# A decoder layer: both LayerNorm candidates beside the ranks, the first q band from rearranged weights, v in the head, the last experts summed on VectorE

### What is the reference?

```python
rw = einsum('bld,d->bl', x, router_w[0]) + router_b[0]
topk_value, topk_index = top_k(rw, 128)
output = zeros; output[b, topk_index] = x[b, l - 1 - topk_index]
x = layernorm(x + output)
q, k, v = tgt @ Wq + bq, src @ Wk + bk, src @ Wv + bv      # per head
weights = softmax(q k^T / sqrt(8));  x = layernorm(x + (weights v) @ Wo + bo)
shared = (silu(x @ Wg_s.T) * (x @ Wu_s.T)) @ Wd_s.T
probs = sigmoid(x @ Wr.T + rb); cw = probs where among the two best, else 0
x = layernorm(x + shared + sum over e of cw[e] * expert_e(x))
```

### What does the change do?

Batch 0's first LayerNorm gets the statistics of both candidates, the plain row and the row plus its mirror image, in front of the ranks; GpSimd takes the power for both, and after the ranks VectorE picks one by `kept`. The first band of q comes from one matmul with weights that are already copied into band order (`wq_band`, and `bq_band` for the bias), then a ScalarE copy and one VectorE pass that takes the high half off the rows of the low half. v of both batches is projected in the head, into the first score buffer, instead of in steps 2 and 4; the ones in `v_aug` are written by ScalarE instead of GpSimd. Ranks, residual and statistics of batch 1 and `q_lo` of batch 0 move from the head behind the first maxima on VectorE; two more k selections and one more q selection move into the steps. At the end VectorE adds the last expert but one too, and the last expert's second half of rows has a bank of its own. The low selection matrices become one tile. The order of split, copy and router in batch 0 changes, and so does the order of the three partial products of each expert (hi hi, lo hi, hi lo).

```diff
-SIDE = {0: (("k0", 3), ("q0", 2)), 1: (("k1", 0), ("q0", 3)), 2: (("v", 0), ("k1", 1)), 3: (("k1", 2),), 4: (("x1T", 1), ("v", 1)),
-        5: (("q1", 0), ("k1", 3)), E_LAG: (("q1s", 0), ("q1s", 1))}
+SIDE = {0: (("k0", 1),), 1: (("k0", 2), ("q0", 1)), 2: (("k1", 0), ("q0", 2)), 3: (("k0", 3), ("q0", 3)), 4: (("k1", 1),),
+        5: (("x1T", 1), ("k1", 2)), 6: (("q1", 0), ("k1", 3)), 8: (("q1s", 0),), 9: (("q1s", 1),)}
         k_bank = (ring[1][:, 0, :], ring[1][:, 1, :])
-        k_sel_bank = (ring[0][:, 0, :], ring[0][:, 1, :], o_bank[:, :])
-        q0_sel_bank = (e_bank[0], e_bank[2])
-        rank_bank = (e_bank[0], e_bank[1])
-        x1T_bank, q_bank = e_bank[2], e_bank[0]
+        v_bank = (ring[0][:, 0, :], ring[0][:, 1, :])
+        rank_bank = (e_bank[0], o_bank)
+        x1T_bank, q_first, q_bank = e_bank[2], e_bank[0][:, 0:T], e_bank[1][:, 0:T]
         def slot_bank(item):
-            return e_bank[SLOT_OF[item] % E_BANKS]
+            return e_bank[(SLOT_OF[item] + 2) % E_BANKS]
+        def rows_of(f, t):
+            bank = e_bank[2] if (f, t) == (B * FFNS - 1, TT - 1) else down_bank[f % 2]
+            return bank[:, D * t:D * (t + 1)]
+            load("row", row_sb[:, :], row_router.to_broadcast([P, D + 1]))
             load("x0", x_sb[:, 0:TT, :], x_rows[:, 0:TT, :])
-            load("row", row_sb[:, :], row_router.to_broadcast([P, D + 1]))
...
+            pool.wait_ge(var_ready, 1)
+            nc.gpsimd.tensor_tensor(var_eps_2[:, :, :], var_eps_2[:, :, :], neg_half[:, :].unsqueeze(1).to_broadcast([P, 2, TT]),
+                                    ALU.pow).then_inc(rstd_2_ready, 1)
+            pool.wait_ge(x1_ready, 1)
+                if f == B * FFNS - 2:
+                    continue
...
+            def v_ones(b):
+                act.wait_ge(v_zero, b + 1)
+                for a in range(2):
+                    nc.scalar.copy(v_aug[:, b, :, 8 * a:8 * a + 8, 16 + DH * a:16 + DH * (a + 1)],
+                                   all_one[:, 0:H // 2 * DH].rearrange("p (h k) -> p h k", k=DH).unsqueeze(1).to_broadcast(
+                                       [P, SC, H // 2, DH]))
+            def first_band_weights():
+                act.wait_ge(ld["wq"], 16)
+                act.wait_ge(band_zero, 2)
+                act.wait_ge(ident_ready, 1)
+                nc.scalar.copy(wq_band[:, :, 0:3, :], wq_sb.rearrange("p (k h) -> p h k", h=H)[:, 0:4, :].unsqueeze(2).to_broadcast(
+                    [P, 4, 3, DH])).then_inc(q_first_ready, 1)
+                nc.scalar.activation(bq_band[:, :, 0:3, :], ident[:, :].rearrange("p (k h) -> p h k", h=H)[:, 0:4, :].unsqueeze(
+                    2).to_broadcast([P, 4, 3, DH]), ACT.Copy, scale=bq_sb).then_inc(q_first_ready, 1)
...
+            def v_of(b):
+                act.wait_ge(v_full, b + 1)
+                v = v_bank[b].rearrange("p (c a h k) -> p c a h k", c=SC, a=2, k=DH)
+                nc.scalar.copy(v_aug[:, b, :, 0:8, 0:DH], v[:, :, 0, :, :])
+                nc.scalar.copy(v_aug[:, b, :, 8:16, DH:2 * DH], v[:, :, 1, :, :]).then_inc(v_ready, 1)
+            def q_first_hi():
+                act.wait_ge(q_full, 1)
+                nc.scalar.copy(q_band[:, 0, 0, :], q_first).then_inc(q_first_ready, 1)
+            def spread_weights():
+                act.wait_ge(rw_dots, 1)
+                for t in range(TT, 2 * TT):
+                    last = nc.scalar.activation(rw_wide[:, t, :], all_one[:, 0:P], ACT.Copy, scale=rw[:, t:t + 1])
+                last.then_inc(rw_ready, 1)
...
-                    act.wait_ge(h_ready, 1)
+                    act.wait_ge(slot_full, SLOT_OF[("oT", 0)] + 1)
...
+            first_band_weights()
+            v_ones(0)
+            v_ones(1)
             k_hi_of(0)
             k_hi_of(1)
+            v_of(0)
+            copy_x1t(0)
+            v_of(1)
+            q_first_hi()
             act.wait_ge(one_rows_ready, 1)
             k_band_of(0)
-            copy_x1t(0)
-            k_band_of(1)
             q_hi_of(0)
-            k_band_of(2)
-            q_band_of(0)
-            q_band_of(1)
-                if n == 3:
+                if n == 0:
+                    spread_weights()
+                if n == 4:
                     normalize_x1()
...
-                if f:
+                if f and f < B * FFNS - 1:
-            scale_rows(B * FFNS - 1)
...
+            def q_first_band():
+                dve.wait_ge(q_first_ready, 3)
+                nc.vector.scalar_tensor_tensor(out=q_band[:, 0, 0, :], in0=q_band[:, 0, 0, :].bitcast(F32), scalar=neg_lo[:, :],
+                                               in1=q_first, op0=ALU.mult, op1=ALU.add).then_inc(q_band_ready, 1)
+            dve.wait_ge(ld["x0"], 16)
+            for t in range(TT):
+                last = nc.vector.bn_stats(stats_2[:, t, :], x_sb[:, t, :])
+            link(row_dots(0))
+            for t in range(TT):
+                last = nc.vector.tensor_scalar(rw_wide[:, t, :], all_one[:, 0:P], rw[:, t:t + 1], None, ALU.mult)
+            last.then_inc(rw_ready, 1)
+            dve.wait_ge(ld["flip0"], 16)
+            link(nc.vector.tensor_tensor(x_sum[:, :, :], x_sb[:, 0:TT, :], flip_sb[:, 0:TT, :], ALU.add))
+            for t in range(TT):
+                last = nc.vector.bn_stats(stats_2[:, TT + t, :], x_sum[:, t, :])
+            link(last)
+            for i in range(2):
+                for t in range(TT):
+                    last = nc.vector.bn_aggr(moments_2[:, i, t, :], stats_2[:, TT * i + t, :])
+            link(last)
+            nc.vector.tensor_scalar(var_eps_2[:, :, :], moments_2[:, :, :, 1], EPS, None, ALU.add).then_inc(var_ready, 1)
             rank_rows(0)
+            dve.wait_ge(rstd_2_ready, 1)
+            nc.vector.tensor_copy(moments_2[:, :, :, 1], var_eps_2[:, :, :])
+            kept_rows(0)
+            link(nc.vector.tensor_tensor(apart[:, :, :], moments_2[:, 1, :, :], moments_2[:, 0, :, :], ALU.subtract))
+            for t in range(TT):
+                nc.vector.scalar_tensor_tensor(out=picked[:, t, :], in0=apart[:, t, :], scalar=kept[:, t:t + 1],
+                                               in1=moments_2[:, 0, t, :], op0=ALU.mult, op1=ALU.add)
             residual_1(0)
-            statistics_of(pre_ln, 0)
-            variance_of(0)
+            for t in range(TT):
+                last = nc.vector.tensor_scalar(x1[:, t, :], pre_ln[:, t, :], picked[:, t, 0:1], picked[:, t, 1:2],
+                                               ALU.subtract, ALU.mult)
+            last.then_inc(x1_ready, 1)
             k_lo_of(0)
-            normalize(x1, pre_ln, 0, 0, x1_ready)
-            row_weights(1)
-            rank_rows(1)
-            q_lo_of(0)
             k_lo_of(1)
-            residual_1(1)
+            q_first_band()
+            row_dots(1).then_inc(rw_dots, 1)
...
+            def split_x2t():
                 src = chain_src("x2T", 0)
+                nc.vector.tensor_copy(x2t_hi[:, 0, :], src[:, 0:T]).then_inc(x2t_hi_ready, 1)
+                dve.wait_ge(x2t_hi_ready, 1)
+                nc.vector.tensor_tensor(x2t_lo[:, 0, :], src[:, 0:T], x2t_hi[:, 0, :].bitcast(F32),
+                                        ALU.subtract).then_inc(x2t_split, 1)
                 nc.vector.tensor_copy(x2t[:, 0, :], src[:, 0:T]).then_inc(x2t_ready, 1)
-                nc.vector.tensor_copy(x2t_hi[:, 0, :], src[:, 0:T]).then_inc(x2t_hi_ready, 1)
...
+            def add_rows(b, t, e, src, dst):
+                return nc.vector.scalar_tensor_tensor(out=dst[:, TT * b + t, :], in0=src,
+                                                      scalar=weight[:, b, t, e - 1:e], in1=x2[:, TT * b + t, :],
+                                                      op0=ALU.mult, op1=ALU.add)
+            def add_last_but_one():
+                f = B * FFNS - 2
+                dve.wait_ge(y_full, f + 1)
+                dve.wait_ge(added, B * EXPERTS - 1)
+                for t in range(TT):
+                    last = add_rows(1, t, EXPERTS - 1, rows_of(f, t), x2)
+                link(last)
             def finish(b):
                 f = FFNS * (b + 1) - 1
-                dve.wait_ge(y_full, f + 1)
-                dve.wait_ge(added, EXPERTS * (b + 1))
-                for t in range(TT):
-                    last = nc.vector.scalar_tensor_tensor(
-                        out=pre_ln[:, TT * b + t, :], in0=down_bank[f % 2][:, D * t:D * (t + 1)],
-                        scalar=weight[:, b, t, EXPERTS - 1:EXPERTS], in1=x2[:, TT * b + t, :], op0=ALU.mult, op1=ALU.add)
-                last.then_inc(y_free, 1)
-                dve.wait_ge(y_free, b + 1)
-                statistics_of(pre_ln, TT * b)
+                if b == 0:
+                    dve.wait_ge(added, EXPERTS)
+                for t in range(TT):
+                    if b == 1 and t == 0:
+                        dve.wait_ge(first_rows_full, 1)
+                    else:
+                        dve.wait_ge(y_full, f + 1)
```

(155 more changed lines are left out.)

46 lines of the change are left out of this document (19 added, 27 removed).

### Where does the old version spend its time?

One profiled execution on the slowest core, in us unless ns is written; L12 is line 12 of the kernel. 1 busy time (PEld: TensorE's weight loads), 2 busy tenths in 40 slices (PEclk: granted clock), 3 DMA queues, 4 the chain that ended last, 5 costly groups with the idle time before them and its releaser, 6 DMA issues.

```text
span 124.3 us, 2639 instructions
## 1 busy us (share of the span) xinstructions
PE 112.3 (90%) x970; PEld 85.4 (69%) x970; DVE 92.5 (74%) x183; ACT 72.4 (58%) x157; POOL 48.6 (39%) x106
## 2 busy tenths in 40 slices
PE   6986889699999999999989799999999999999910
PEld 6964556367555555545446386999999999999910
DVE  5678889766898988988725548785897699966441
ACT  0404746767898988989956570555355615535500
POOL 7952006413838659577500200032333304422430
PEclk9999999999999999999999999999999999999997
DMA  3799920000000000000000000000000000100001
GB/s 77 220 337 424 427 122 3 0 5 0 0 0 5 5 0 5 0 0 0 5 0 0 0 5 0 0 0 0 5 0 0 0 0 11 42 0 0 0 0 42
DMA packets 2860, 5.41 MB, mean 44 GB/s; under 512 B 416, under 2 KB 2208, under 8 KB 2464
## 3 DMA queue, kind: packets, MB, share of 16 engines
q1 hardware_dynamic: 1840, 4.46, 9.4%
q10 hardware_dynamic: 1008, 0.80, 2.1%
HBM read 4.99 MB, written 0.26 MB: 42 GB/s over the span
## 4 chain that ended last, share of the span: by engine, by line
PE 78%; DVE 8%; DMA 4%; issue 3%; ACT 2%; POOL 2%; POOLq 1%; SPq 0%; DVEq 0%; ACTq 0%
PE ring L991 21%; PE o_bank L919 14%; PE e_bank L1008 12%; PE ring L861 9%; PE e_bank L895 7%; DMA row_sb<-row_router_dram 4%; PE e_bank L904 2%; PE e_bank L786 2%; PE e_bank L794 2%; PE e_bank L1030 2%; DVE x L548 1%; DVE junk L566 1%; POOL rstd L267 1%; PE e_bank L907 1%; DVE rw_wide L570 1%
## 5 line engine op out<-in xcount | busy, mean ns | idle before, releaser
L724 DVE TENSOR_REDUCE neg_max<-ring 128x2 f32<-128x1024 f32 x32 | 37.7, 1221 | 5.5 <-PE ring L861 5.4
L429 ACT ACTIVATE probs<-e_bank 128x512 f32<-128x512 f32 x64 | 34.2, 600 | 6.4 <-PE e_bank L895 6.3
L338 POOL TENSOR_TENSOR x<-x,scaled 128x256 f32<-128x256 f32 x16 | 11.9, 742 | 30.9 <-ACT scaled L472 19.6
L919 PE MATMUL o_bank<-probs,v_aug 128*32 128x256 f32 x256 | 20.4, 391 | 0.0
L895 PE MATMUL e_bank<-q_max,k_band 32*128 32x256 f32 x128 | 20.0, 328 | 0.0
L1008 PE MATMUL e_bank<-wd_sb,ctx_sb 128*128 128x128 f32 x144 | 18.9, 275 | 0.0
L1008 PEld LDWEIGHTS e_bank<-wd_sb,ctx_sb 128*128 128x128 f32 x144 | 17.5, 191 | 0.2 <-DVE ctx_sb L702 0.2
L472 ACT ACTIVATE scaled<-e_bank,weight 128x128 f32<-128x128 f32 x28 | 8.8, 364 | 13.0 <-PE e_bank L1008 13.0
L861 PE MATMUL ring<-k_band,q_band 32*128 32x512 f32 x64 | 16.0, 492 | 0.3 <-ACT q_band L374 0.3
L694 DVE SCALAR_TENSOR_TENSOR silu<-tanh_sb,ring 128x512 f32<-128x512 f32 x18 | 12.3, 685 | 5.0 <-ACT tanh_sb L456 4.7
L702 DVE TENSOR_TENSOR ctx_sb<-ring,silu 128x512 f32<-128x512 f32 x18 | 12.4, 692 | 3.6 <-PE e_bank L1008 3.2
(11 more groups left out here) (136 smaller groups left out, 190.8 us busy)
## 6 DMA issues: line engine op xcount, KB each, us to landing
wg_sb<-w_gate_dram SPq DMA_DIRECT2D x1, 1152.0 KB, 8.2
wu_sb<-w_up_dram SPq DMA_DIRECT2D x1, 1152.0 KB, 10.6
wd_sb<-w_down_dram SPq DMA_DIRECT2D x1, 1152.0 KB, 12.6
ctx_sb<-ctx_t_dram ACTq DMA_DIRECT2D x2, 256.0 KB, 5.6
x_sb<-x_rows_dram SPq DMA_DIRECT2D x2, 128.0 KB, 4.2
flip_sb<-x_flip_dram SPq DMA_DIRECT2D x2, 128.0 KB, 5.7
out_dram<-x SPq DMA_DIRECT2D x2, 128.0 KB, 1.8
bias_sb<-bv_bo_br_dram ACTq DMA_DIRECT2D x1, 68.0 KB, 5.8
```

Source lines behind the costliest of these rows:

```text
L338: nc.gpsimd.tensor_tensor(x2_b, x2_b, scaled[:, m % 2, :], ALU.add).then_inc(added, 1)
L429: nc.scalar.activation(probs[:, w % 3, 2 * jp + half, :, :], src[:, :].rearrange("p (c t) -> p c t", c=2), ACT.Exp, scale=SCALE).then_inc( ...
L724: nc.vector.tensor_reduce(neg_max[:, g, t, 2 * jp:2 * jp + 2], ring[n % 2][:, :, :], AX.X, ALU.max, negate=True).then_inc(maxima, 1)
L919: last = nc.tensor.matmul(o_bank[32 * j:32 * j + 32, 0:T], v_aug[:, b, 2 * cp + cc, 4 * I_OF[s] + j, :], probs[:, w % 3, j, cc, :], start= ...
```

### How long did it take before?

| What | Value |
|---|---|
| time, median of 2 runs | 126.61 us (126.35 to 126.87) |
| the profiled execution | 126.85 us, span 124.3 us |
| PE busy | 112.3 us (90%) |
| DVE busy | 92.5 us (74%) |
| ACT busy | 72.4 us (58%) |
| POOL busy | 48.6 us (39%) |
| PE busy from 12.00 to 16.80 | 3.66 of 4.80 us |
| PE and DVE busy from 16.80 to 33.20 | 15.13 and 13.16 of 16.40 us |
| PE and DVE busy from 33.20 to 60.00 | 26.80 and 24.43 of 26.80 us |
| PE and DVE busy from 60.00 to 73.20 | 11.87 and 6.14 of 13.20 us |
| PE and DVE busy from 73.20 to 115.70 | 42.50 and 32.62 of 42.50 us |
| PE and DVE busy from 115.70 to 124.30 | 2.90 and 3.42 of 8.60 us |

### Did it help?

New time over old: 1.027, so slower.

The changed kernel takes 131.28 us (median of 11 runs, 129.59 to 146.78) against 127.14 us of the kernel before in the same sessions: a ratio of 1.027, 95% interval 1.021 to 1.033. In some executions of every kernel here, the one before too, TensorE's clock stays down for longer and the time is higher; medians contain them, ratios leave them out. The profiled execution took 130.89 us, span 129.2 us.

A forecast was written before the change was run, and what follows sets the result against it. The prediction took VectorE's path to bound the head and TensorE, busy without a gap, the stretch after the first steps. Head, steps and end summed as 126.6 - 1.2 + 0.3 - 0.3 = 125.4 us, range 124.0 to 126.5.

The forecast's parts named there:

- TensorE is busy without a gap, and the rest shifts along: After the first steps behind the first scores: TensorE always busy, so later work merely moves with it; no further gain or loss.
- mere relief for TensorE: In the first steps: TensorE sheds the v projections but takes two k selections; counted within 0.3 us lost.
- Head: Up to the first scores: ranks about 1.2 us later, x at about 12.7, first scores near 15.6, gain 1.2 us.
- Steps, clock apart: Behind the first scores: VectorE gets back some 2.2 us, mostly swallowed by waits for scores; 0.3 us lost.
- The rival that the forecast named: Ramp: moved VectorE work and batch 1's late x cost over 1.5 us, eating the head's gain; 126.8 us, no separate chance.
- End: At the end: GpSimd's last add of 0.72 us goes, VectorE does that expert in some 0.6 us; 0.3 us gained.

### Why was the prediction wrong?

The forecast was 125.4 us, within 124.0 to 126.5; measured were 131.28 us, 2.7% slower. "Matmuls of ones" below are added matmuls whose results nobody reads.

- **Main cause: TensorE's clock.** From 24.4 to 38.0 us of the changed kernel's profile TensorE was granted half its clock (0.50, that is 1.2 of 2.4 GHz); in the same stretch of the kernel before it was 1.00. From the first scores to the first reciprocal behind the attention the kernel before takes 45.86 us (16.81 to 62.67), the changed one 51.24 (15.76 to 67.00), and the changed one with 8 matmuls of ones put into TensorE's waits, clock 1.00, 46.91 (15.40 to 62.31): of the 5.38 us lost, 4.33 come back with the clock, read from one execution of each. With 14 such matmuls the whole kernel is level with the one before, 126.87 us, ratio 1.000 (0.996 to 1.005). The Trainium skill (TensorE: Matmul & The Clock Gate, section "What's actually happening") says that the clock is throttled by default and that activity releases it. The runs agree with the second half, as matmuls of ones alone brought the 0.50 back to 1.00; what the default is, none of them shows.
- **The step that failed** was "TensorE is busy without a gap, and the rest shifts along", and v's matmuls, as they left the steps, were booked as mere relief for TensorE: the forecast took TensorE's speed as given. Before the fall, from 15.8 to 24 us, TensorE did 28 matmuls in 8.2 us; the kernel before did 30 in 7.2 us from 16.8 on (records of the profile; some matmuls, those of ones among them, have two). The change took v's matmuls out of the steps and put waits into them: 1.0 us for batch 1's row weights at 18.36 us and 0.9 us for a maximum at 24.15 us, behind which the clock fell, at 24.4 us.
- **Which part of the change lets it fall** is shown only in part. In the kernel before, v's move by itself gave 129.7 us at the least, and with matmuls of ones of v's shape at its old place 126.90 (ratio 1.002): there TensorE's missing work is shown as the cause. In the changed kernel v put back did not help, 130.35 us (1.026, interval 1.011 to 1.041); but this also left the head without matmuls in v's place, and in its one profile the clock fell there already, with 0.50 from 14 to 16 us, so what v's move does in the changed kernel stays open. Batch 1's ranks put back ahead of the first scores gave a ratio of 0.986 (0.968 to 1.004), with 125.0 us in the two runs that kept the clock and 129.2 and 129.7 in the two that did not: it speaks for the late ranks as the other part, but four runs and that interval leave it short of shown.
- **Head: right.** Ranks 1.2 us later was forecast, 1.1 measured; x at 12.7, measured 12.75; first scores at 15.6, measured 15.76, a gain of 1.05 instead of 1.2 us (15.40 and 15.54 in the profiles of the two kernels with matmuls of ones, whose heads are the same). That both candidates of the LayerNorm bring next to nothing was right: what they save behind the ranks they cost ahead of them.
- **Steps, clock apart: too small a term.** 0.3 us was forecast as lost to the moved VectorE work. With the clock kept up by 8 matmuls of ones the lead of 1.41 us at the first scores is 0.36 at the reciprocal (62.31 against 62.67), 1.05 us lost, with batch 1's residual, statistics and x on the chain, on which the matmuls of ones themselves cost about 0.1 us. The rival that the forecast named, that the moved work and batch 1's late x eat the head's gain and leave 126.8 us, is what the kernel comes to with its clock kept up: 126.87 us with 14 such matmuls, 127.56 (ratio 1.003) with 8.
- **Experts, not forecast.** Of the 0.36 us nothing is left when GpSimd takes the power of the last LayerNorm: 120.91 with the 8 matmuls of ones against 120.72 before. VectorE is where it goes: it stands still for 0.28 us ahead of a silu (at 101.20 us) for no reason that the profile shows, batch 0's last sum and statistics, now taken half by half, last from 102.53 to 104.19 us instead of 102.42 to 103.95, and TensorE waits 0.3 us for a silu, which it did not before. How much each costs was not tried.
- **End: right in kind, too large.** From the start of the last projections of the experts to that power it is 5.21 us before (115.51 to 120.72) and 5.09 after (120.47 to 125.56): 0.1 instead of 0.3 us. The last sum starts 0.25 us earlier, counted from there, and its two halves with a link between give 0.13 back.

### What carries over to other kernels?

Before work is taken away from TensorE, or put ahead of it, look at the granted clock in the stretch and at how many matmuls stand in it: work that looked hidden in its waits may be what holds the clock up. If a stretch gets slower on TensorE at the same busy share, compare matmul counts and the clock line; a few matmuls of ones into a free bank, in the waits, tell in one run whether the clock is the cause. And work that is moved off the head is only hidden if nothing soon behind it waits for its result: here batch 1's x did.

### What did the runs show of the hardware that was not expected?

- The clock fell without any long wait of TensorE: the longest between the first scores and the fall were 1.0 and 0.9 us, while the kernel before waits 1.2 us once (up to 24.25 us) and keeps it.
- Busy time does not show it: 13.28 us busy with 62 matmuls at half clock, 13.70 us with 117 at full. The Trainium skill (Trainium Kernel Development and Optimization, section "Performance Expectations") calls matmul busy time a bad metric for how close a kernel is to its bound; these two lines agree, with the clock as a reason beside the page's own, that matmuls are pipelined.
- Half the clock for 13.5 us cost 4.33 us, less than half of the stretch. With its clock kept up TensorE has gaps there (12.78 of 14.00 us busy), which may be a reason; that is not shown.
